# A denominator sum moved from VectorE to GpSimd and ScalarE, and a gather issued one step later, in a two-layer recurrent and attention kernel

**Profiler page.** How to read it: one execution, slowest core, us unless ns; L and a number is a source line. 1 busy time by engine, 2 the same in 40 slices (tenths; PEclk the granted TensorE clock), 3 DMA queues, 4 the chain that set the end, 5 groups by cost and what they waited for, 6 DMA issues and landing times.

```text
span 1207.7 us, 28517 instructions
## 1 busy us (share of the span) xinstructions
PE 1069.6 (89%) x8602; PEld 685.4 (57%) x8602; DVE 958.7 (79%) x2148; ACT 879.5 (73%) x2187; POOL 790.2 (65%) x1147
## 2 busy tenths in 40 slices
PE   2666369989996689999999999999999999999986
PEld 1555247767774455656565556555555665565553
DVE  6779989979995578888887888788778788888861
ACT  2555338767875378888888888888788888888874
POOL 4476668668775366667666776677667766776641
PEclk9766689999997699999999999999999999999998
DMA  9511112112111322333233323332232223322310
GB/s 274 154 39 37 34 52 57 45 46 54 49 51 32 99 66 66 90 81 84 65 89 78 88 66 81 81 92 66 66 94 81 78 69 92 87 72 69 88 37 11
DMA packets 148172, 89.35 MB, mean 74 GB/s; under 512 B 73080, under 2 KB 137272, under 8 KB 147768
## 3 DMA queue, kind: packets, MB, share of 16 engines
q1 hardware_dynamic: 143928, 79.01, 25.0%
q0 software_dynamic: 4096, 8.53, 2.4%
HBM read 55.91 MB, written 31.47 MB: 72 GB/s over the span
## 4 chain that ended last, share of the span: by engine, by line
PE 52%; issue 5%; ACT 4%; DVE 4%; DMA 2%; POOL 0%; SPq 0%; another core or an unknown queue 0%; DVEq 0%; POOLq 0%
PE PS L1954 8%; PE PS L1944 6%; PE PS L1926 6%; PE PS L2019 5%; PE PS L2041 5%; PE PS L2033 4%; ACT PT L1800 4%; DVE bm L1590 3%; PE PS L2006 3%; PE PS L1996 3%; PE PS L1896 3%; PE PS L1968 3%; PE PS L2050 2%; PE PS L1984 2%; PE PS L1904 1%
## 5 line engine op out<-in xcount | busy, mean ns | idle before, releaser
L1590 DVE TENSOR_REDUCE bm<-PS 128x16 f32<-128x1024 f32 x256 | 312.2, 1219 | 34.4 <-PE PS L1926 27.4
L1800 ACT ACTIVATE PT<-PS 128x1024 f32<-128x1024 f32 x256 | 262.0, 1024 | 21.0 <-PE PS L1944 17.6
L1954 PE MATMUL PS<-PT,rows 128*32 128x256 f32 x2048 | 138.0, 387 | 2.2 <-ACT OT L1805 2.2
L1479 POOL TENSOR_TENSOR Pr<-Pr,linv 128x512 f32<-128x512 f32 x128 | 131.9, 1041 | 5.0
L1774 ACT ACTIVATE Pr<-PS,nmf 128x256 f32<-128x256 f32 x256 | 117.1, 473 | 0.4 <-DVE nmf L1610 0.4
L1610 DVE TENSOR_REDUCE nmf<-PS 128x4 f32<-128x1024 f32 x64 | 78.3, 1224 | 44.2 <-PE PS L2019 44.2
L1926 PE MATMUL PS<-KS,QS 48*128 48x256 bf16 x1024 | 101.4, 277 | 9.6 <-DVE bm L1590 6.3
L1944 PE MATMUL PS<-QS,KS 51*128 51x256 bf16 x1024 | 99.5, 273 | 11.0 <-ACT PT L1800 5.6
L469 POOL DMA_INDIRECT xs_dram<-rows,slot x64 | 65.6, 1025 | 40.0 <-DVEq L703 22.3
L1012 PE MATMUL PS<-S,wmix 128*128 128x256 f32 x192 | 69.8, 451 | 17.6 <-DVE diff L731 17.1
L1954 PEld LDWEIGHTS PS<-PT,rows 128*32 128x32 f32 x2048 | 54.5, 109 | 46.4 <-issue 19.6
(11 more groups left out here) (257 smaller groups left out, 2833.7 us busy)
## 6 DMA issues: line engine op xcount, KB each, us to landing
wsel<-in_qkv_w SPq DMA_DIRECT2D x128, 96.0 KB
parts_dram<-parts SPq DMA_DIRECT2D x32, 384.0 KB
QS<-parts_dram SPq DMA_DIRECT2D x64, 96.0 KB
KS<-parts_dram SPq DMA_DIRECT2D x64, 96.0 KB
xs_dram<-zero_t SPq DMA_DIRECT2D x1, 4752.0 KB, 26.2
xs_t<-xs_dram SPq DMA_DIRECT2D x72, 66.0 KB, 1.8
ys_dram<-ys_t SPq DMA_DIRECT2D x72, 64.0 KB, 1.6
QS<-parts_dram SPq DMA_DIRECT2D x64, 64.0 KB
```

What stands on the lines that cost most here:

```text
L1479: pool.tensor_tensor(Pr[i][:, qt, :, :], Pr[i][:, qt, :, :], linv[:, i, qt, :].unsqueeze(2).broadcast_to([P, 2, SEQ]), ALU.mult).then_inc( ...
L1590: dve.tensor_reduce(bm[:, i // 2, :, 2 * (i % 2):2 * (i % 2) + 2, :].rearrange("p q r b -> p r q b"), bS.rearrange("p (r q b k) -> p r q b ...
L1800: act.activation(PT[i % 4][:, :, :], shifted_bank(t, i).rearrange("p (r k) -> p r k", r=2), ACT.Exp).then_inc(s_exp, 1)
L1954: last = pe.matmul(bC[j * VC:(j + 1) * VC, 0:SEQ], V2[q][:, kt, 4 * g + j, :], PT[(2 * g + j // 2) % 4][:, j % 2, kt * SEQ:(kt + 1) * SEQ] ...
```

**Old kernel.**

| | before |
|---|---|
| time, median of three runs | 1212.86 us |
| the profiled execution's own time | 1209.96 us |
| its span | 1207.7 us |
| mean granted TensorE clock | 0.94 |
| busy in the span: PE, DVE, ACT, POOL | 1069.6, 958.7, 879.5, 790.2 us |
| first matmul of layer one (L1885) | 385.8 us into the span |
| L746, the denominator's sum on DVE, 128x256, mean of one in 150 to 330 us | 675 ns |
| L371, an addition of the same shape on POOL, mean of one | 788 ns |
| L871, a copy of the same shape on ACT, mean of one | 355 ns |
| L367, the denominator's product on POOL: idle before, in 150 to 330 us | 28.1 us |

**Computes.**

```python
def step(carry, kv):                      # over the tokens of a sequence
    aa, bb, pp = carry
    k_t, v_t = kv
    ww = u + k_t
    p = jnp.maximum(pp, ww)
    e1 = jnp.exp(pp - p)
    e2 = jnp.exp(ww - p)
    wkv_t = (e1 * aa + e2 * v_t) / (e1 * bb + e2 + 1e-09)
    ...
x = L0_attn_x
xn = _layernorm(x, axis=-1)
s = _L0_attn_ref(xn, ...)                 # r * wkv, projected
g = _silu(_L0_ffn_ref(xn, ...))           # experts, chosen by nearest centroid, plus xn
x = x + s * g
xn = _layernorm(x, axis=-1)
...                                       # layer one
```

**Modification.** The sum e1\*bb + e2 + 1e-9 was one instruction on VectorE. It is now split for the sequences from 7 on: ScalarE writes e2 + 1e-9 into a tile of its own (`weights`), and GpSimd adds that to the product, after its additions for the numerator (`denominator`). The first seven sequences keep the sum on VectorE. `TAKE`, the step at which the gather of the first tokens for layer one begins, goes from 20 to 21, and with it all that depends on it. The semaphore for the centroids' norms is merged into the one for the ranks, with no change in order.

```diff
-        TAKE = 20
+        TAKE = 21
...
+        weight = two("weight_eps", [P, SEQ])
+        eps_c = sb("eps_c", [P, 1])
...
+            pool.memset(eps_c[:, :], WKV_EPS)
...
+            def denominator(t, q):
+                pool.wait_ge(s_dp, t + 1)
+                pool.wait_ge(s_we2, t + 1 - EARLY)
+                pool.tensor_tensor(den[q % 2][:, :], den[q % 2][:, :], weight[q % 2][:, :], ALU.add).then_inc(s_den, 1)
...
                 if runs(m[0]) and not early(m[0]):
                     products(pool, *m)
+                    denominator(*m)
                 if runs(d[0]):
                     divide(*d)
                 skip(quad, p, 2)
                 if runs(w[0]):
                     weigh(*w)
...
-                    dve.wait_ge(s_ny, 1)
+                    dve.wait_ge(s_cnt, 1)
...
-                dve.wait_ge(s_cnt, c + 1)
+                dve.wait_ge(s_cnt, c + 2)
...
                 if runs(m[0]):
                     if early(m[0]):
                         products(dve, *m)
-                    denominator(*m)
+                        denominator(*m)
...
+            def weights(t, q):
+                act.wait_ge(s_ex, t + 1)
+                after(act, s_den, t - 1)
+                act.activation(weight[q % 2][:, :], ex[q % 2][:, 2, :], ACT.Identity, bias=eps_c[:, 0:1]).then_inc(s_we2, 1)
...
                 if runs(e[0]):
                     exps(*e)
                 if runs(b[0]):
                     keys_values(*b)
+                if runs(e[0]) and not early(e[0]):
+                    weights(*e)
                 experts(quad, p, 2)
...
-            pe.matmul(psP[:, 0:NE], neg1[:, :], cTsq[:, :], start=True, stop=True).then_inc(s_ny, 1)
+            pe.matmul(psP[:, 0:NE], neg1[:, :], cTsq[:, :], start=True, stop=True).then_inc(s_cnt, 1)
```

More of the change, by code:

```diff
@@ L271, in layer_zero @@
         s_setv = sem("setup_dve")
-        s_ny = sem("centroid_norms_in_psum")
         s_take = sem("intake_chain")
@@ L285, in layer_zero @@
         s_hot = sem("experts_chosen")
-        s_cnt = sem("ranks_in_psum")
+        s_cnt = sem("centroid_norms_and_ranks_in_psum")
         s_slot = sem("slots_ready")
@@ L311, in layer_zero @@
         s_ex = sem("exponentials_ready")
+        s_we2 = sem("weight_eps_ready")
         s_ev = sem("weighed_values_ready")
```

**Effect.** New time over old: 1.0062, so slower.

| | before | after |
|---|---|---|
| time, median (range) | 1212.78 us (1212.35 to 1213.04) | 1219.81 us (1218.77 to 1222.81) |
| ratio to before, 95% interval | | 1.0062 (1.0044 to 1.008) |
| the profiled execution's own time, and its span | 1209.96, 1207.7 us | 1218.77, 1217.0 us |
| busy PE, DVE, ACT, POOL | 1069.6, 958.7, 879.5, 790.2 us | 1069.5, 944.4, 889.3, 805.0 us |
| first matmul of layer one | 385.8 us | 395.3 us |

The changed kernel is 7.0 us slower (1219.81 - 1212.78). Layer one takes 821.9 us in one trace (1207.7 - 385.8) and 821.7 us in the other, so the loss lies in layer zero.

What follows compares the result with a forecast made beforehand. TensorE was taken to set the pace of full steps, at 8.37 us. 1212.9 - 4.9 (later gather) + 0.8 (ScalarE in the drain) + 0.75 (GpSimd there) = 1209.5 us, range 1207.0 to 1212.7 us.

Steps and rivals of the forecast that it cites:

- The later gather: At step 20 of layer zero, GpSimd's 6.94 us stand before the gather nearly all comes back one step later: 4.9 us.
- The step that failed: In layer zero's full steps TensorE sets the pace, so work moved to ScalarE and GpSimd leaves the 8.37 us step unchanged.
- The cost of the instruction: ScalarE's write of e2 + epsilon in layer zero was put at 0.4 us a step.
- The rival that was named: ScalarE's write between exponentials and experts' copies costs TensorE 0.3 us in each of 25 steps: 1217 us; slower had 0.09.
- The drain: Layer zero's last steps, where 0.8 us for ScalarE's queue and 0.75 us for GpSimd's additions are given back.
- GpSimd's part: In layer zero's last step, GpSimd's additions stand before the three skip adds and the last product: 0.75 us.
- ScalarE's part: In layer zero's last steps, TensorE waits for ScalarE, whose queue gets 0.4 us longer in two steps: 0.8 us.
- VectorE's relief: In layer zero's full steps, taking 0.67 us a step from VectorE leaves the 8.37 us step as it is.

Runs made afterwards that it cites:

- e2: Not a run but a value in the kernel's code: the term of the sum e1*bb + e2 + 1e-9, read as `ex[q % 2][:, 2, :]`.

**Why the prediction was wrong.**

**The outcome and its main cause.** The changed kernel took 1219.81 us, 7.0 us more than the 1212.78 us of before, and 1209.5 us had been forecast. The cause is the place of one new ScalarE instruction, the write of e2 + epsilon: it stands in ScalarE's order ahead of the copy of `xsT`, and TensorE's next transpose waits for that copy because both use one PSUM buffer. Full steps became 0.4 us longer by it, as much as that wait grew (from 0.65 to 1.05 us). With that instruction alone added to a kernel that had the later gather, the sum left on VectorE, the time rose from 1207.44 to 1218.35 us. With the full change and only that instruction moved behind ScalarE's copies for the experts it was 1206.09 us. These three times were measured together with the kernel before at 1211.85 us. The ratio to before is 0.9951 (0.9928 to 0.9974) with the write moved; for the change as it stands, measured apart from them, it is 1.0062 (1.0044 to 1.008).

**The later gather: right.** The forecast was 4.9 us back, since GpSimd's wait of 6.94 us before the gather is less than a step. Alone, the later gather brought 4.4 us (1211.85 to 1207.44 us; ratio 0.9959, interval 0.9939 to 0.998), and the step with the stall went from 13.31 to 8.43 us.

**The step that failed: that full steps stay at 8.37 us.** The prediction read TensorE's 59.84 busy us of 60 as proof that TensorE alone sets the pace, and ScalarE's 47.53 of 60 as slack to put 0.4 us into. A busy share says nothing about one place in an order. Full steps went to 8.77 us, 0.4 us longer, with the write in place, and stayed at 8.37 to 8.38 us in the three experiments that had it elsewhere or left it out. From step 12 to step 33, without the step that had held the gather's stall, that is 7.7 us in the trace of after (3.18 + 4.15 + 0.41), and it uses up the gather's gain by itself.

The trace of before held the answer. In one full step ScalarE's copy of `xsT` ended at 281.46 us and TensorE's weight load for the transpose that waits for it began at 281.57 us, 0.11 us later; every full step has 0.11 or 0.12 us there, in both kernels. A wait that is released at the last moment has no slack, however full the waiting engine looks. TensorE looked full because the row of the matmuls before this load (start 280.73 us, 1.02 us long) ends at 281.75 us, after the next matmul's start at 281.60 us: the records of TensorE overlap, and a short wait disappears under them. The weight-load rows showed it, with 0.65 us idle before this load in every full step. The Trainium skill, Perfetto Trace Analysis, section Tensor Engine Instruction (MATMUL, LD_WEIGHTS), states that a matmul's reported end is estimated from the instruction's size, "so the TE profile time is a model, not a measurement". The rows of these traces fit that: of the 0.40 us added to the wait, the matmul row shows 0.25 us idle, the weight-load row 0.40 us (0.65 to 1.05).

**The cost of the instruction.** 0.4 us had been put down for ScalarE's write, and that was its size in the queue: its row shows 0.51 us, but the next copy starts 0.41 us after it begins. The Trainium skill, ScalarE: Activation LUTs, section What ACT_TABLE_LOAD costs, says that activations back to back overlap by about 93 ns; the activation and the copy behind it here overlap by 0.51 - 0.41 = 0.10 us, which agrees.

**The rival that was named: the place right, the path wrong.** As the strongest way to a slower kernel the prediction gave 1217 us for 0.3 us on TensorE's path in each of 25 steps, and put only 0.09 on slower. The place was named rightly, between the exponentials and the experts' copies, but the path named, over the gate's tanh and VectorE, was not the one. That 1217 us lies near the measured 1219.81 us is in part luck: the step cost was put too low, and so was the loss in the drain. VectorE's wait for the gate did grow from 0.48 to 1.47 us in one full step, but TensorE didn't wait longer for what comes of it: over eight full steps the idle time before the weight loads for the hidden tile was 2.3 us in both kernels. With the write moved away VectorE's wait was still 1.08 us at a step of 8.38 us. The only wait of TensorE that grew is the one for the copy of `xsT`, by 3.2 us over the eight steps, which became 3.18 us longer. The copy of the hidden tile right behind it was as tight, 0.11 us before the load that waits for it, and no kernel had a second buffer for either. So what a second buffer for `xsT` alone would bring stays open.

**The drain: GpSimd's part right, ScalarE's part too small.** GpSimd's addition ahead of the last reciprocal and product was to cost 0.75 us; from the scan of step 35 to layer one it is 9.01 us for 8.26 us, and 9.00 us in both other kernels with the sum on GpSimd. ScalarE's write was to cost 0.8 us over two steps. The three steps from 32 to 35 took 4.08 us longer (28.51 for 24.43 us): 0.41, 1.74 and 1.93 us. In the last two TensorE's waits grew by more than 0.4 us, from 1.29 to 1.83 us and from 1.57 to 2.10 us, and behind them the granted clock read 0.56 for 3.9 us and 0.51 for 3.0 us, its 1.2 GHz level for most of both. One part can be told from the other in the first of the two steps: in the kernel with the write but the sum left on VectorE, it had the same wait of 1.83 us, the clock stayed at 1.00, and the step took 8.63 us, for 8.07 us before and 9.81 us in the changed kernel. So 0.56 us of the 1.74 us came without any fall of the clock, and 1.18 us more in the execution where it fell. Of these up to 0.16 us can lie with the sum on GpSimd, since with it and without the early write the same step took 8.10 and 8.23 us. In the second step the clock fell in both of these kernels (9.92 and 10.08 us), and no trace has that wait at full clock. Taking 0.53 us for the longer wait there leaves an estimated 1.4 us for the clock.

**VectorE's relief: right.** Taking 0.67 us a step from VectorE was to bring nothing. The full step is 8.77 us with or without it where the write stands in the way, and 8.37 us with or without it where it doesn't. The times of the change with the write moved (1206.09 us) and of the later gather alone (1207.44 us) can't be told apart by their intervals. The whole gain that is sure comes from the gather.

**What to carry to other kernels.**

Before an instruction goes into an engine's order, look at what stands behind it there, find who waits for that, and subtract the release from the waiter's start: the 0.11 us between them here meant no slack, whatever the engine's busy share. For TensorE look at the weight loads' idle time, since matmul rows can overlap and hide a wait. If an added instruction has no early reader, put it behind the tight handoffs: here the same write cost 10.9 us in one place and nothing a few instructions later.

**What the runs showed of the hardware.**

TensorE's granted clock stayed at 1.00 in the last steps of the kernel before, where TensorE waited 1.29 and 1.57 us; in the changed kernel, with waits of 1.83 and 2.10 us at the same places, it fell to 0.56 and 0.51. The length of the wait alone doesn't decide it: with the write but the sum left on VectorE, the same wait of 1.83 us was followed by 7.8 us at 1.00, and the next one, 2.11 us, by 3.3 us at 0.54. An instruction of 0.4 us on another engine cost 1.7 and 1.9 us in the two steps in which the clock fell, and 0.56 us in the first of them where it didn't.

The Trainium skill, TensorE: Matmul & The Clock Gate, Part 1, tells of the two levels, 1.2 and 2.4 GHz; the traces fit that: 1.00 is the upper one, and 0.51 to 0.56 lie near 0.50, the lower one.
